# Half of a softmax column sum moved from TensorE matmuls to one VectorE reduce, and a cast moved in the layer-norm pass

## The chip, the cores and the metric

The kernel runs on all eight NeuronCores of one Trainium2 chip. Each core takes one of the eight batch elements and runs the same program on it; the cores exchange nothing. The metric is the device time of the slowest core in microseconds (us).

## The reference

Each core has one x of 4096 tokens by 2048 features. With 16 heads of 128 features:

```
xn   = layernorm(x)
q,k,v = xn Wq' + bq + lora, ...            # rank-16 updates
s    = q k' * 128**-0.5                     # per head, 4096 x 4096
attn = softmax(s)                           # exp, divided by its sum over the keys
a    = attn v
out  = x + (a Wo' + bo + lora) + alpha * (sign(layernorm(xn)*gamma + beta) sign(W - rowmean(W))' + bias)
```

The part that matters is the softmax: each query needs the sum of exp over all 4096 keys.

## The kernel before

The kernel is a chain of blocks, each with its own semaphores, and every engine executes its instructions in the order in which they are written.

**Block 1, the layer norms.** 32 iterations over tiles of 128 tokens. In each, `stats_pass` (lines 239 to 262) runs twice, once on `xf` (the tile of x) and once on `xn32` (the normalised tile). It is a chain between VectorE (DVE) and ScalarE (ACT): reduce_sum (L239), two small products (L241, L243), a Square with accumulation on ACT (L248) whose element output goes to the scratch tile `abf`, then a product, Ln and Exp on ACT, and one more product. Between the two passes DVE writes `xn32` (L297) and casts it to bfloat16 in `xnbf` (L302). TensorE (PE) transposes `xnbf` (L319, L330), later `abf` when it holds the signs (L342, L355), and DVE copies the transposes out.

**Block 2** makes q, k and v. **Blocks 4a and 4b** are the two output projections. The change doesn't touch them.

**Block 3, attention.** It loops over 16 heads, and in a head over 8 chunks of 512 queries (`qc`); 128 chunks in all. Scores are kept transposed: keys on partitions, queries along the row. There are NT = 32 blocks of 128 keys, taken two at a time as 16 groups. For each group:

- PE makes two score blocks of 128x512 into a PSUM bank of `sg3` (L685, function `emit_S`), three groups ahead;
- ACT takes the exp of both blocks at once (L705) into `pT2[qsl]`, which holds the 32 blocks of a chunk one after the other, 512 elements of bfloat16 each;
- PE multiplies the two blocks with the values into `avp[qsl]` (L715).

After the 16 groups PE makes the first three score groups of the next chunk. Then come 32 matmuls with a column of ones as weights (L732), one for each key block. They add up, in the other `avp` bank, the exps over all keys: a row of 512 sums. DVE takes the reciprocal (L740) into `rec2` and copies the unnormalised result to `obuf` (L744).

Then `emit_normalize(pending)` is written for the chunk before this one: PE waits for `sumfree`, which is the reciprocal just issued, and spreads the older reciprocals over 128 partitions with an fp32 matmul of one row (L573, two records); DVE multiplies (L578) into `ostg`; and ACT waits for that product to issue the store (L582). The exps of the next chunk are written behind this wait on ACT.

At a head's end no scores are made ahead. PE transposes the next head's values (L597), and ACT squares its keys and queries for a bound on the scores (L616, L621, L625).

Of the kernel before, what the change touches and what calls it, by code (L numbers as in the profile page):

```python
# [9 lines left out]
BF16 = mybir.dt.bfloat16  # L10
AF = mybir.ActivationFunctionType
ALU = mybir.AluOpType
AX = mybir.AxisListType
# [21 lines left out]
def build_nc(T, D):  # L35
# [3 lines left out]
    NT = T // 128  # L39
# [9 lines left out]
    nc = bass.Bass("TRN2", target_bir_lowering=False)  # L49
# [41 lines left out]
    ones_bfc = nc.alloc_sbuf_tensor("ones_bfc", [128, 1], BF16)  # L91
# [10 lines left out]
    def S(name):  # L102
        if name not in sems:
            sems[name] = Sem(nc, name)
        return sems[name]
# [9 lines left out]
    xf = [es_p1.enter_context(nc.sbuf_tensor(f"xf{i}", [128, D], F32)) for i in range(2)]  # L115
    xn32 = es_p1.enter_context(nc.sbuf_tensor("xn32", [128, D], F32))
    xnbf = es_p1.enter_context(nc.sbuf_tensor("xnbf", [128, D], BF16))
    abf = es_p1.enter_context(nc.sbuf_tensor("abf", [128, D], BF16))
# [107 lines left out]
    with nc.Block() as block:  # L226
        @block.sync
        def _(sync):
            ldx = [S("p1_ldx0"), S("p1_ldx1")]
            dv = S("p1_dv")  # L230
            ac = S("p1_ac")
            pe = S("p1_pe")
            sta = S("p1_sta")
            evA = S("p1_evA")
            evB = S("p1_evB")
            xf_last = {}

            def stats_pass(src, act_dv_wait=None):
                v_sum = dv.inc(nc.vector.reduce_sum(stat[:, 0:1], src, axis=AX.X))  # L239
                nc.vector.wait_ge(dv.h, v_sum)  # L240
                v_mu = dv.inc(nc.vector.tensor_scalar_mul(stat[:, 2:3], stat[:, 0:1], INV_D))  # L241
                nc.vector.wait_ge(dv.h, v_mu)
                v_nm = dv.inc(nc.vector.tensor_scalar_mul(stat[:, 3:4], stat[:, 2:3], -1.0))  # L243
                nc.scalar.wait_ge(pe.h, pe.v)
                if act_dv_wait is not None:
                    nc.scalar.wait_ge(dv.h, act_dv_wait)
                nc.scalar.wait_ge(dv.h, v_nm)
                a_sq = ac.inc(nc.scalar.activation(abf.ap(), src, AF.Square,  # L248
                                                   bias=stat[:, 3:4],
                                                   accum_out=stat[:, 1:2]))  # L250
                nc.vector.wait_ge(ac.h, a_sq)
                v_var = dv.inc(nc.vector.tensor_scalar_mul(stat[:, 4:5], stat[:, 1:2], INV_D))
                nc.scalar.wait_ge(dv.h, v_var)
                a_ln = ac.inc(nc.scalar.activation(stat[:, 7:8], stat[:, 4:5], AF.Ln,
                                                   bias=EPS))
                nc.scalar.wait_ge(ac.h, a_ln)
                a_r = ac.inc(nc.scalar.activation(stat[:, 5:6], stat[:, 7:8], AF.Exp,
                                                  scale=-0.5))
                nc.vector.wait_ge(ac.h, a_r)
                v_nmr = dv.inc(nc.vector.tensor_scalar(  # L260
                    stat[:, 6:7], stat[:, 2:3], stat[:, 5:6], -1.0, ALU.mult, ALU.mult))
                return v_nmr, a_sq
# [20 lines left out]
            for t in range(NT):  # L283
                sl = t % 2
                if t + 1 < NT:
# [6 lines left out]

                nc.vector.wait_ge(ldx[sl].h, ldx[sl].v)
                nc.scalar.wait_ge(ldx[sl].h, ldx[sl].v)
                v_nmr, a_sq1 = stats_pass(xf[sl].ap())
                nc.vector.wait_ge(dv.h, v_nmr)
                v_xn = dv.inc(nc.vector.tensor_scalar(  # L297
                    xn32.ap(), xf[sl].ap(), stat[:, 5:6], stat[:, 6:7],
                    ALU.mult, ALU.add))
                xf_last[t] = (v_xn, a_sq1)  # L300
                nc.vector.wait_ge(dv.h, v_xn)
                v_xnbf = dv.inc(nc.vector.tensor_copy(xnbf.ap(), xn32.ap()))  # L302
                v_nmr2, _ = stats_pass(xn32.ap(), act_dv_wait=v_xn)
                nc.vector.wait_ge(dv.h, v_nmr2)
                v_u = dv.inc(nc.vector.tensor_scalar(
                    xn32.ap(), xn32.ap(), stat[:, 5:6], stat[:, 6:7],
# [20 lines left out]
                if NCH > 8:  # L327
                    nc.tensor.wait_ge(evB.h, evB.v)
                    for j in range(8, NCH):
                        ins = nc.tensor.transpose(ptrB[:, (j - 8) * 128:(j - 7) * 128],  # L330
                                                  xnbf[:, j * 128:(j + 1) * 128], ident[:])
                        if j == NCH - 1:
                            pe.inc(ins)
                    nc.vector.wait_ge(pe.h, pe.v)
                    evB.inc(nc.vector.tensor_copy(
                        xn_v[:, 8:NCH, t * 128:(t + 1) * 128],
                        ptrB[:].rearrange("p (c n) -> p c n", n=128)[:, 0:NCH - 8, :]))

                nc.tensor.wait_ge(ac.h, a_s)
                nc.tensor.wait_ge(evA.h, evA.v)  # L340
# [11 lines left out]
                if NCH > 8:  # L352
                    nc.tensor.wait_ge(evB.h, evB.v)
                    for j in range(8, NCH):
                        ins = nc.tensor.transpose(ptrB[:, (j - 8) * 128:(j - 7) * 128],  # L355
                                                  abf[:, j * 128:(j + 1) * 128], ident[:])
                        if j == NCH - 1:
                            pe.inc(ins)
                    nc.vector.wait_ge(pe.h, pe.v)
                    evB.inc(nc.vector.tensor_copy(  # L360
                        aac_v[:, 8:NCH, (t % 2) * 128:(t % 2) * 128 + 128],
                        ptrB[:].rearrange("p (c n) -> p c n", n=128)[:, 0:NCH - 8, :]))

                if t % 2 == 1:
                    nc.scalar.wait_ge(evA.h, evA.v)
# [155 lines left out]
    es_p3 = ExitStack()  # L521
# [4 lines left out]
    pT2 = [es_p3.enter_context(nc.sbuf_tensor(f"pT{i}", [128, NT * 512], BF16)) for i in range(2)]  # L526
# [3 lines left out]
    negc2 = [es_p3.enter_context(nc.sbuf_tensor(f"negc{i}", [128, 1], F32)) for i in range(2)]  # L530
    rec2 = [es_p3.enter_context(nc.sbuf_tensor(f"rec2{i}", [1, 512], F32)) for i in range(2)]
    obuf = [es_p3.enter_context(nc.sbuf_tensor(f"obuf{i}", [128, 512], F32)) for i in range(2)]
    ostg = [es_p3.enter_context(nc.sbuf_tensor(f"ostg{i}", [128, 512], BF16)) for i in range(2)]
    sg3 = [es_p3.enter_context(nc.psum_tensor(f"sg3{i}", [128, 1024], F32)) for i in range(3)]
    avp = [es_p3.enter_context(nc.psum_tensor(f"avp{i}", [128, 512], F32)) for i in range(2)]

    with nc.Block() as block:
        @block.sync
        def _(sync):
# [3 lines left out]
            pe = S("p3_pe")  # L543
            dv = S("p3_dv")
            ac = S("p3_ac")
# [12 lines left out]
            def take_bank():  # L558
                b = rot["i"] % 3
                rot["i"] += 1  # L560
                for (sem, val) in bank_waits[b]:
                    nc.tensor.wait_ge(sem.h, val)
                bank_waits[b] = []
                return b
# [93 lines left out]
            for h in range(H):  # L658
                sl = h % 2
# [17 lines left out]
                for qc in range(NQC):  # L677
                    qsl = qc % 2
                    q0 = qc * 512

                    def emit_S(g, dstv, dstb, qq0):
                        b = take_bank()
                        for j in range(2):
                            kt = 2 * g + j
                            ins = nc.tensor.matmul(  # L685
                                sg3[b][:, j * 512:(j + 1) * 512],
                                kT_b[sl][:, kt * 128:(kt + 1) * 128],
                                qT_b[sl][:, qq0:qq0 + 512],
                                start=True, stop=True, skip_group_check=True)
                            if j == 1:  # L690
                                pe.inc(ins)
                        dstv.append(pe.v)
                        dstb.append(b)
# [6 lines left out]
                    for g in range(NKG):  # L700
# [12 lines left out]
                        for j in range(2):  # L713
                            kt = 2 * g + j
# [3 lines left out]
                                start=(kt == 0), stop=(kt == NT - 1),  # L718
                                skip_group_check=True))
                        if g + 3 < NKG:  # L720
                            emit_S(g + 3, s_done, s_bank, q0)
                    if qc + 1 < NQC:
                        s_done_cur, s_bank_cur = [], []
                        for g0 in range(min(3, NKG)):
                            emit_S(g0, s_done_cur, s_bank_cur, (qc + 1) * 512)
                    osl = 1 - qsl
                    if sumfree:
                        nc.tensor.wait_ge(dv.h, sumfree)
                    if avfree[osl]:
                        nc.tensor.wait_ge(dv.h, avfree[osl])  # L730
                    for kt in range(NT):
                        pe.inc(nc.tensor.matmul(  # L732
                            avp[osl][0:1, 0:512], ones_bfc.ap(),
                            pT2[qsl][:, kt * 512:(kt + 1) * 512],
                            start=(kt == 0), stop=(kt == NT - 1),
                            skip_group_check=True))
                    av_done = pe.v
                    av_done_slot[qsl] = pe.v
                    nc.vector.wait_ge(pe.h, av_done)
# [370 lines left out]
```

## Time and profile before

| | us |
|---|---|
| median of the three runs | 9374.33 |
| the three runs | 9447.39, 8890.06, 9374.33 |
| the profiled execution, time | 8890.06 |
| the profiled execution, span of its slowest core (core 5) | 8888.5 |
| fastest and slowest core of that execution | 8878.9, 8888.5 |
| TensorE busy, share of the span | 73% |
| ScalarE busy, share of the span | 28% |
| VectorE busy, share of the span | 24% |

The span is the time from a core's first to its last instruction. Busy shares are averages over blocks with different limits, so a block is read on its own: where its chunks repeat, the timeline of one chunk shows which wait ends last. "Idle before ... <-" names what released an engine. Matmuls overlap in the pipeline, so a row of n matmuls in the timeline gives their spacing better than the mean duration of one.

### The profile page before, as it was taken

The page shows a single profiled execution, that of the slowest core. Times are in us where ns is not written, and L with a number is a line of the kernel's source. Part 1 is how long each engine was busy: PE and PEld are TensorE (multiplying, and loading weights), DVE is VectorE, ACT ScalarE, POOL GpSimd, SP SyncE. Part 2 cuts the span into 40 slices and gives each one's busy share as a digit, 9 for nine tenths or more (in the row PEclk, how much of TensorE's full clock was granted, in tenths as well). Part 3 has the DMA queues.
Part 4 walks back from the last instruction along what each step waited for, and adds up shares of the span by engine and source line. Part 5 has one row for each costly group of instructions (what it writes and reads, how often), then busy time and mean ns, then how long its engine had stood idle before and what let it go on. Part 6 is the DMA issues. An engine that isn't in the chain of part 4 may idle for free. (4 is left out here: it accounts for less than half of the span.)

```text
span 8888.5 us, 73427 instructions; the slowest of 8 cores (8878.9 to 8888.5 us)
## 1 busy us (share of the span) xinstructions
PE 6511.8 (73%) x27064; PEld 2541.4 (29%) x27064; DVE 2114.5 (24%) x2142; ACT 2505.2 (28%) x2455; POOL 3.7 (0%) x17
## 2 busy tenths in 40 slices
PE   1111588888888777777777777777778776897399
PEld 0111233333333222222222222222222222333143
DVE  3666311111111111111111111111111112112533
ACT  1222100000000444454444444444444443000100
POOL 0000000000000000000000000000000000000000
PEclk9999989889889888888888888888888887898699
DMA  1111111111111000000000000000000001443344
GB/s 34 62 62 62 48 56 51 55 57 51 55 55 43 31 18 18 19 4 18 18 18 5 18 18 18 16 7 18 18 18 4 18 4 52 163 152 116 109 173 149
DMA packets 171885, 425.33 MB, mean 48 GB/s; under 512 B 26005, under 2 KB 107925, under 8 KB 142869
## 3 DMA queue, kind: packets, MB, share of 16 engines
q1 hardware_dynamic: 80922, 269.60, 9.2%
q10 hardware_dynamic: 90624, 151.02, 4.6%
q8 instruction: 235, 3.85, 0.2%
q14 instruction: 104, 0.85, 0.0%
HBM read 269.58 MB, written 150.99 MB: 47 GB/s over the span
## 5 line engine op out<-in xcount | busy, mean ns | idle before, releaser
L705 ACT ACTIVATE pT<-sg,negc 128x1024 bf16<-128x1024 f32 x2048 | 2109.4, 1134 | 1959.8 <-DVE ostg L578 1775.2
L715 PE MATMUL avp<-pT,vh 128*128 128x512 bf16 x4096 | 1374.6, 420 | 420.5 <-ACT pT L705 416.8
L685 PE MATMUL sg<-qT,kT 128*128 128x512 bf16 x4096 | 1333.6, 421 | 0.0
L740 DVE RECIPROCAL rec<-avp 1x512 f32<-1x512 f32 x128 | 428.3, 3346 | 3478.0 <-PE avp L732 3478.0
L732 PE MATMUL avp<-pT,ones_bfc 128*1 128x512 bf16 x4096 | 904.6, 379 | 0.0
L482 PE MATMUL pgA<-xn_fm,wT 128*128 128x512 bf16 x3072 | 728.0, 400 | 25.2 <-DVE wT L467 25.2
L482 PE MATMUL pgB<-xn_fm,wT 128*128 128x512 bf16 x3072 | 726.8, 399 | 25.2 <-DVE wT L467 25.2
L715 PEld LDWEIGHTS avp<-pT,vh 128*128 128x128 bf16 x4096 | 335.1, 104 | 1406.2 <-issue 1336.5
L685 PEld LDWEIGHTS sg<-qT,kT 128*128 128x128 bf16 x4096 | 433.4, 106 | 606.5 <-issue 219.1
L573 PE MATMUL avp<-rec,ones_f32r 1*128 1x512 f32 x256 | 235.6, 1019 | 457.0 <-DVE rec L740 457.0
L616 ACT ACT_TABLE_LOAD x1 | 1.3, 1283 | 1878.7 <-DMA qT<-s_qT 1878.7
L732 PEld LDWEIGHTS avp<-pT,ones_bfc 128*1 128x1 bf16 x4096 | 333.3, 84 | 560.7 <-issue 54.2
L872 PE MATMUL pa<-woT,o_sp 128*128 128x512 bf16 x2048 | 465.8, 381 | 7.9 <-ACT oBs L854 7.9
L1039 PE MATMUL pf<-swT,a_sp 128*128 128x512 bf16 x2048 | 466.2, 381 | 1.1 <-DVE swT L1006 1.1
L482 PEld LDWEIGHTS pgA<-xn_fm,wT 128*128 128x128 bf16 x3072 | 307.1, 102 | 437.3 <-issue 122.2
L482 PEld LDWEIGHTS pgB<-xn_fm,wT 128*128 128x128 bf16 x3072 | 306.9, 102 | 436.4 <-issue 120.7
L342 PE MATMUL ptrA<-ident,abf 128*128 128x128 bf16 x256 | 32.4, 306 | 400.3 <-ACT abf L313 400.3
L319 PE MATMUL ptrA<-ident,xnbf 128*128 128x128 bf16 x256 | 32.4, 307 | 324.7 <-DVE xnbf L302 324.7
L872 PEld LDWEIGHTS pa<-woT,o_sp 128*128 128x128 bf16 x2048 | 190.3, 98 | 275.6 <-issue 65.0
L1039 PEld LDWEIGHTS pf<-swT,a_sp 128*128 128x128 bf16 x2048 | 190.3, 98 | 243.1 <-issue 32.8
L460 PE MATMUL ptrW<-ident,wbf 128*128 128x128 bf16 x768 | 88.6, 287 | 179.5 <-DVE wbf L451 134.2
L621 PE MATMUL sg<-sq,ones_bfc 128*1 128x512 bf16 x256 | 126.2, 540 | 106.4 <-ACT sq L616 93.0
(122 smaller groups left out, 3121.6 us busy)
## 6 DMA issues: line engine op xcount, KB each, us to landing
xf<-x SPq DMA_DIRECT2D x32, 1024.0 KB, 4.9
x_sp<-x SPq DMA_DIRECT2D x32, 1024.0 KB, 6.7
out<-res ACTq DMA_DIRECT2D x64, 512.0 KB, 3.2
ord<-out SPq DMA_DIRECT2D x32, 1024.0 KB, 6.7
out<-res4b ACTq DMA_DIRECT2D x64, 512.0 KB, 4.1
s_a<-a_acc ACTq DMA_DIRECT2D x16, 1024.0 KB, 5.1
wbuf<-wq SPq DMA_DIRECT2D x16, 1024.0 KB, 5.4
wbuf<-wk SPq DMA_DIRECT2D x16, 1024.0 KB, 5.4
```

The lines of the kernel that those rows point to most:

```text
L319: ins = nc.tensor.transpose(ptrA[:, j * 128:(j + 1) * 128], xnbf[:, j * 128:(j + 1) * 128], ident[:])
L460: ins = nc.tensor.transpose(ptrW[:, j * 128:(j + 1) * 128], wbf[sl][:, (half + j) * 128:(half + j + 1) * 128], ident[:])
L482: pe.inc(nc.tensor.matmul(pg[:, k * 512:(k + 1) * 512], wT[sl][:, ic * 128:(ic + 1) * 128], xn_fm[:, ic * T + tc * 512: ic * T + (tc + 1) ...
L573: pv = pe.inc(nc.tensor.matmul(avp[pqsl][:], ones_f32r.ap(), rec2[pqsl][0:1, :], start=True, stop=True))
L621: pe.inc(nc.tensor.matmul(sg3[b][0:1, 0:512], ones_bfc.ap(), sq3b[psl][:, tc * 512:(tc + 1) * 512], start=True, stop=True))
L685: ins = nc.tensor.matmul(sg3[b][:, j * 512:(j + 1) * 512], kT_b[sl][:, kt * 128:(kt + 1) * 128], qT_b[sl][:, qq0:qq0 + 512], start=True, s ...
L705: e = ac.inc(nc.scalar.activation(pT2[qsl][:, g * 1024:(g + 1) * 1024], sg3[s_bank[g]][:], AF.Exp, bias=negc2[sl].ap()))
L715: pe.inc(nc.tensor.matmul(avp[qsl][:], vh2[sl][:, kt * 128:(kt + 1) * 128], pT2[qsl][:, kt * 512:(kt + 1) * 512], start=(kt == 0), stop=(k ...
L732: pe.inc(nc.tensor.matmul(avp[osl][0:1, 0:512], ones_bfc.ap(), pT2[qsl][:, kt * 512:(kt + 1) * 512], start=(kt == 0), stop=(kt == NT - 1), ...
L740: v_rec = dv.inc(nc.vector.reciprocal(rec2[qsl][0:1, :], avp[osl][0:1, 0:512]))
L872: pe.inc(nc.tensor.matmul(pa[psl][:, ocs * 512:(ocs + 1) * 512], o_sp[sl][:, ic * 512 + tt * 128: ic * 512 + tt * 128 + 128], woT[:, ic * ...
L1039: pe.inc(nc.tensor.matmul(pf[psl][:, ocs * 512:(ocs + 1) * 512], a_sp[sl][:, ic * 512 + tt * 128: ic * 512 + tt * 128 + 128], swT[:, ic * ...
```

## The change

In block 1 `stats_pass` gets its scratch tile and its waits as arguments. The first pass still squares into `abf`, the second now into `xnbf`. ACT waits for the last transposes that read the tile in question, no longer for all PE work issued so far. The second pass is now written ahead of the cast of `xn32` to `xnbf`, and the cast waits for the second Square.

In block 3 a VectorE instruction is added for each chunk. It waits for the chunk's last exp, reads the first 16 of the 32 blocks of `pT2[qsl]` and adds them elementwise over the blocks into `psum_part[qsl]` (128 partitions by 512, bfloat16). The access pattern has the block index innermost: 16 elements that lie 512 elements (1,024 bytes) apart are summed to one output, 512 times. The 32 matmuls of L732 become 16, for the blocks 16 to 31. Behind them PE waits for the reduce, and one more matmul with the column of ones adds `psum_part`.

```diff
-                v_nmr2, _ = stats_pass(xn32.ap(), act_dv_wait=v_xn)
+                v_nmr2, a_sq2 = stats_pass(xn32.ap(), xnbf.ap(), act_dv_wait=v_xn,
+                                           act_pe_wait=xnbf_free[0], dv_wait=v_xn)
                 nc.vector.wait_ge(dv.h, v_xn)
+                nc.vector.wait_ge(ac.h, a_sq2)
                 v_xnbf = dv.inc(nc.vector.tensor_copy(xnbf.ap(), xn32.ap()))
...
+                    NTH = NT // 2
+                    nc.vector.wait_ge(ac.h, ac.v)
+                    with nc.allow_low_precision(reason="..."):
+                        v_part = dv.inc(nc.vector.tensor_reduce(
+                            psum_part[qsl].ap(),
+                            pT2[qsl].ap().rearrange("p (kt q) -> p q kt", q=512)[:, :, 0:NTH],
+                            axis=AX.X, op=ALU.add))
                     osl = 1 - qsl
                     if sumfree:
                         nc.tensor.wait_ge(dv.h, sumfree)
                     if avfree[osl]:
                         nc.tensor.wait_ge(dv.h, avfree[osl])
-                    for kt in range(NT):
+                    for kt in range(NTH, NT):
                         pe.inc(nc.tensor.matmul(
                             avp[osl][0:1, 0:512], ones_bfc.ap(),
                             pT2[qsl][:, kt * 512:(kt + 1) * 512],
-                            start=(kt == 0), stop=(kt == NT - 1),
+                            start=(kt == NTH), stop=False,
                             skip_group_check=True))
+                    nc.tensor.wait_ge(dv.h, v_part)
+                    pe.inc(nc.tensor.matmul(
+                        avp[osl][0:1, 0:512], ones_bfc.ap(), psum_part[qsl].ap(),
+                        start=False, stop=True, skip_group_check=True))
```

## Rows read from the trace of the kernel before

**Rows 1.** The page: span, then busy us, share and instructions of each engine.

```profile
span 8888.5 us, 73427 instructions; the slowest of 8 cores (8878.9 to 8888.5 us)
PE 6511.8 (73%) x27064; PEld 2541.4 (29%) x27064; DVE 2114.5 (24%) x2142; ACT 2505.2 (28%) x2455; POOL 3.7 (0%) x17
```

**Rows 2.** Windows, the attention block: length, busy us and count by engine, PE clock.

```profile
2923.00:7504.00 4581.00, 3560.13 (x13293) 1229.52 (x13291) 777.88 (x714) 2227.01 (x2123) 0.00 (x0) 0.85 0.04 14
```

**Rows 3.** Waits of ACT in the attention block: us in total, times, longest.

```profile
ACT pT L705 <- DVE ostg L578: 1775.2, 111, 16.4
ACT sq L616 <- DVE ostg L578: 183.1, 13, 14.9
ACT pT L705 <- PE sg L685: 179.6, 333, 9.4
```

**Rows 4.** Timeline at one chunk's end: start, us, engine, line, count, idle before.

```profile
5015.66 1.18 ACT L705 ACTIVATE pT<-sg,negc 128x1024 bf16<-128x1024 f32 x1
...
5016.98 0.59 PE L715 MATMUL avp<-pT,vh 128*128 128x512 bf16 x2 [0.41 <-ACT pT L705]
...
5017.41 1.46 PE L685 MATMUL sg<-qT,kT 128*128 128x512 bf16 x6
...
5018.80 7.07 PE L732 MATMUL avp<-pT,ones_bfc 128*1 128x512 bf16 x32
5025.97 3.35 DVE L740 RECIPROCAL rec<-avp 1x512 f32<-1x512 f32 x1 [27.82 <-PE avp L732]
5029.25 0.62 DVE L744 COPY obuf<-avp 128x512 f32<-128x512 f32 x1
...
5029.46 1.77 PE L573 MATMUL avp<-rec,ones_f32r 1*128 1x512 f32 x2 [3.60 <-DVE rec L740]
5031.41 0.69 DVE L578 TENSOR_TENSOR ostg<-obuf,avp 128x512 bf16<-128x512 f32 x1 [1.54 <-PE avp L573]
5032.17 0.33 ACTq L582 DMA_DIRECT2D s_o<-ostg  x1
5032.66 1.11 ACT L705 ACTIVATE pT<-sg,negc 128x1024 bf16<-128x1024 f32 x1 [15.82 <-DVE ostg L578]
```

**Rows 5.** Timeline of VectorE: reciprocals of consecutive chunks.

```profile
3398.37 3.35 DVE L740 RECIPROCAL rec<-avp 1x512 f32<-1x512 f32 x1 [27.55 <-PE avp L732]
...
3432.42 3.35 DVE L740 RECIPROCAL rec<-avp 1x512 f32<-1x512 f32 x1 [27.65 <-PE avp L732]
```

**Rows 6.** Timeline at a head's end, the same columns.

```profile
5173.49 11.16 ACT L705 ACTIVATE pT<-sg,negc 128x1024 bf16<-128x1024 f32 x11 [0.50 <-PE sg L685]
...
5185.31 7.07 PE L732 MATMUL avp<-pT,ones_bfc 128*1 128x512 bf16 x32
...
5192.49 3.35 DVE L740 RECIPROCAL rec<-avp 1x512 f32<-1x512 f32 x1 [26.26 <-PE avp L732]
```

**Rows 7.** Groups by line: count, busy us, mean ns of one, idle before.

```profile
L732 PE MATMUL avp<-pT,ones_bfc 128*1 128x512 bf16 x4096 | 904.6, 379 | 0.0
L573 PE MATMUL avp<-rec,ones_f32r 1*128 1x512 f32 x256 | 235.6, 1019 | 457.0 <-DVE rec L740 457.0
```

**Rows 8.** Groups by line, VectorE: reduces, a cast, the reciprocal.

```profile
L239 DVE TENSOR_REDUCE stat<-xf 128x1 f32<-128x2048 f32 x32 | 72.8, 2276 | 5.8 <-DMA xf<-x 5.8
L630 DVE TENSOR_REDUCE mxs<-mxp 1x1 f32<-1x8 f32 x32 | 4.8, 149 | 3.3
L302 DVE CAST xnbf<-xn 128x2048 bf16<-128x2048 f32 x32 | 39.3, 1227 | 3.3
L740 DVE RECIPROCAL rec<-avp 1x512 f32<-1x512 f32 x128 | 428.3, 3346 | 3478.0 <-PE avp L732 3478.0
```

**Rows 9.** Timeline after a chunk's restart; two PE rows before the clock rises.

```profile
5034.83 1.06 PE L685 MATMUL sg<-qT,kT 128*128 128x512 bf16 x2
...
5040.40 0.59 PE L715 MATMUL avp<-pT,vh 128*128 128x512 bf16 x2
```

**Rows 10.** Timeline: L573 of a chunk in which the clock is low throughout.

```profile
5282.33 2.04 PE L573 MATMUL avp<-rec,ones_f32r 1*128 1x512 f32 x2 [3.60 <-DVE rec L740]
```

**Rows 11.** Timeline in block 1, around the cast.

```profile
406.13 1.34 DVE L297 TENSOR_SCALAR xn<-xf,stat 128x2048 f32<-128x2048 f32 x1
407.57 1.23 DVE L302 CAST xnbf<-xn 128x2048 bf16<-128x2048 f32 x1
...
408.72 2.28 DVE L239 TENSOR_REDUCE stat<-xn 128x1 f32<-128x2048 f32 x1
409.05 1.01 PE L319 MATMUL ptrA<-ident,xnbf 128*128 128x128 bf16 x8 [9.90 <-DVE xnbf L302]
409.86 1.06 PE L330 MATMUL ptrB<-ident,xnbf 128*128 128x128 bf16 x8
```

**Rows 12.** Groups by line, block 1: the VectorE products that follow the second statistics.

```profile
L309 DVE TENSOR_TENSOR xn<-xn,gb_g 128x2048 f32<-128x2048 f32 x32 | 73.3, 2292 | 3.7 <-DVE xn L305 0.5
L305 DVE TENSOR_SCALAR xn<-xn,stat 128x2048 f32<-128x2048 f32 x32 | 43.1, 1346 | 3.8 <-DVE stat L260 0.5
L324 DVE COPY xn_fm<-ptrA 128x1024 bf16<-128x1024 bf16 x32 | 21.9, 684 | 0.0
```

More of the change, by code:

```diff
@@ L236, in _, with stats_pass @@
             xf_last = {}
-            def stats_pass(src, act_dv_wait=None):
+            abf_free = [0]
+            xnbf_free = [0]
+            def stats_pass(src, scratch, act_dv_wait=None, act_pe_wait=None,
+                           dv_wait=None):
+                if dv_wait is not None:
+                    nc.vector.wait_ge(dv.h, dv_wait)
                 v_sum = dv.inc(nc.vector.reduce_sum(stat[:, 0:1], src, axis=AX.X))
@@ L243, in stats_pass @@
                 v_nm = dv.inc(nc.vector.tensor_scalar_mul(stat[:, 3:4], stat[:, 2:3], -1.0))
-                nc.scalar.wait_ge(pe.h, pe.v)
+                if act_pe_wait is not None:
+                    nc.scalar.wait_ge(pe.h, act_pe_wait)
                 if act_dv_wait is not None:
@@ L247, in stats_pass @@
                 nc.scalar.wait_ge(dv.h, v_nm)
-                a_sq = ac.inc(nc.scalar.activation(abf.ap(), src, AF.Square,
+                a_sq = ac.inc(nc.scalar.activation(scratch, src, AF.Square,
                                                    bias=stat[:, 3:4],
@@ L294, in _ @@
                 nc.scalar.wait_ge(ldx[sl].h, ldx[sl].v)
-                v_nmr, a_sq1 = stats_pass(xf[sl].ap())
+                v_nmr, a_sq1 = stats_pass(xf[sl].ap(), abf.ap(),
+                                          act_pe_wait=abf_free[0])
                 nc.vector.wait_ge(dv.h, v_nmr)
@@ L337, in _ @@
                         ptrB[:].rearrange("p (c n) -> p c n", n=128)[:, 0:NCH - 8, :]))
+                xnbf_free[0] = pe.v
                 nc.tensor.wait_ge(ac.h, a_s)
@@ L362, in _ @@
                         ptrB[:].rearrange("p (c n) -> p c n", n=128)[:, 0:NCH - 8, :]))
+                abf_free[0] = pe.v
                 if t % 2 == 1:
@@ L532, in build_nc @@
     obuf = [es_p3.enter_context(nc.sbuf_tensor(f"obuf{i}", [128, 512], F32)) for i in range(2)]
+    psum_part = [es_p3.enter_context(nc.sbuf_tensor(f"psum_part{i}", [128, 512], BF16)) for i in range(2)]
     ostg = [es_p3.enter_context(nc.sbuf_tensor(f"ostg{i}", [128, 512], BF16)) for i in range(2)]
@@ L725, in _ @@
                             emit_S(g0, s_done_cur, s_bank_cur, (qc + 1) * 512)
+                    NTH = NT // 2
+                    nc.vector.wait_ge(ac.h, ac.v)
+                    with nc.allow_low_precision(reason="bf16 partial of softmax sums; fp32 accum inside the reduce and in the final PSUM accumulation"):
+                        v_part = dv.inc(nc.vector.tensor_reduce(
+                            psum_part[qsl].ap(),
+                            pT2[qsl].ap().rearrange("p (kt q) -> p q kt", q=512)[:, :, 0:NTH],
+                            axis=AX.X, op=ALU.add))
                     osl = 1 - qsl
```

## The prediction

> **What bounds the kernel now.** I read the page first. The span is 8888.5 us, PE is busy for 73% of it, and neither ACT nor DVE passes 28% [rows 1]. That looks like a kernel limited by TensorE, so that matmuls taken away would be time gained. An average over blocks can't decide this, so I cut out the attention block with the windows view: 4581 us, over half of the span, with PE busy for 3560 us (78%), ACT 2227 us and DVE 778 us [rows 2]. No engine is full there. Something serial must run between them.
>
> The waits of ACT say what. ACT stood 1775.2 us before exps in 111 places, released each time by the product `ostg` of L578 [rows 3], 16 us a time. The timeline shows one such stretch link by link [rows 4]. Take t0 = 5016.84, the end of the chunk's last exp (5015.66 + 1.18). PE starts its last two value matmuls at 5016.98, makes six score matmuls, and runs the 32 sum matmuls from 5018.80 to 5025.87. The reciprocal starts at 5025.97. PE waits for it and starts L573 at 5029.46. The product starts at 5031.41, the store is issued at 5032.17, and the next exp starts at 5032.66. ACT idles for the whole 15.82 us, because the store's wait stands ahead of the exps in its queue. Then 16 exps follow, and the same again. Reciprocals of neighbouring chunks are 34.05 us apart [rows 5].
>
> So a chunk is a loop of exps, tail, exps, tail, and all of the tail is on the path. Its first part, from t0 to the reciprocal, is what the change edits: 5025.97 - 5016.84 = **9.13 us**. At a head's end there are no scores to make ahead. There the last exp ends at 5173.49 + 11.16 = 5184.65 and the reciprocal starts at 5192.49 [rows 6], so the part is **7.84 us**. There are 112 chunks of the first kind and 16 of the second.
>
> **The change, part by part.**
>
> *Matmuls removed.* 32 sum matmuls become 17 for each chunk. By the group row they take 904.6 / 4096 = 0.221 us each [rows 7], so 15 x 128 x 0.221 = 424 us of PE work goes. It is work on the path today. It is worth all of this only if nothing else in the tail ends later.
>
> *The reduce added.* It can't start before t0, since it waits for the last exp, although it reads only blocks written much earlier. It begins about 0.14 us after t0, the gap that PE shows behind an exp [rows 4]. It reads 16 x 512 = 8192 elements in each partition. The reduce rows give the rate for elements that lie side by side: (2276 - 149) / (2048 - 8) = 1.043 ns for each, plus 0.14 us fixed [rows 8]. At that rate it would last 8192 x 1.043 + 140 = 8.68 us. That is already more than the 7.07 us of all 32 matmuls it partly replaces, because in one matmul of 0.221 us PE adds 128 x 512 elements, and DVE at that rate 128 x 212.
>
> *How much slower a stepped read is.* No row of DVE reads elements 1,024 bytes apart, so this price is unknown. The bound from below is the cast, 1227 / 2048 = 0.60 ns an element [rows 8], which would give 5.1 us. It would be a gain, and I keep it as a rival. The bound from above is the slowest element rate of any large DVE row, the reciprocal's (3346 - 140) / 512 = 6.26 ns [rows 8]. That is 51 us and would add some 5,500 us. It is another operation, on one partition and from PSUM, so I give it almost no weight. In between, the reduce's own 1.043 ns is the nearest row. But the cast shows that two neighbouring fp32 values, 8 bytes, can be fetched in 1.2 ns; a stepped read uses 2 bytes of what such a fetch could bring and has to fetch again for every element. I judge that fetches set the pace then, between 1 and 2 of the reduce's element times, nearer to two. I take 1.7: 8192 x 1.043 x 1.7 + 140 = **14.66 us**. Two full element times give 17.2 us.
>
> The Trainium skill has a page on it, Vector Engine (DVE) Microarchitecture Reference, section 5.2, Measured stream behaviour on trn2: a source stream that hops at every element is given there as 1.73 ns a column instead of 1.05, for 4-byte elements in another operation. By that figure the reduce would be an estimate of 14.3 us and the whole sum some 45 us lower than mine. No row here shows a stepped read, so the trace neither agrees nor disagrees.
>
> *The tail after.* PE meanwhile does its value and score matmuls and only 16 sum matmuls. It is done near 5018.80 + 16 x 0.221 = 5022.3, and waits for the reduce until 5016.84 + 0.14 + 14.66 + 0.14 = 5031.8. The gap behind DVE (0.14) is that between the reciprocal's end and L573 [rows 4]. Then comes one matmul. After 9.5 us without work PE is at the lower clock: after a shorter pause, before 5034, pairs of 128x512 matmuls take 1.06 us against 0.59 us later [rows 9]. A pair is one spacing and one duration, with spacings of 512 columns at 1.2 and 2.4 GHz (0.43 and 0.21), so a single one takes 0.63 us. With 0.10 us to the reciprocal [rows 4], the part from t0 is 0.14 + 14.66 + 0.14 + 0.63 + 0.10 = 15.67 us.
>
> - 112 chunks: (15.67 - 9.13) x 112 = 732 us.
> - 16 heads' ends: (15.67 - 7.84) x 16 = 125 us. There all that PE did in the tail is covered by the reduce too.
> - L573 at the low clock throughout: its two records are busy 235.6 / 128 = 1.84 us in the mean [rows 7], after a pause of only 3.6 us. Where PE is wholly at the low clock they take 2.04 us [rows 10]. (2.04 - 1.84) x 128 = 26 us.
>
> Everything behind the reciprocal is unchanged, and the queue behind the wait moves with it: L573, the product, the store, the next exps. The next chunk's first groups are computed at the low clock today too [rows 9], so the longer pause adds nothing there. DVE has room: 15 us more in a period of some 40 us.
>
> *Block 1.* The cast keeps its 1.23 us, and it only moves on the same serial DVE chain: today it sits between L297 and the second reduce while ACT has nothing to do [rows 11], afterwards between the second statistics and L305, where ACT has nothing to do either. PE's transposes of `xnbf` start later but take 2 us (409.05 to 410.92) and are covered by L305, L309 and L311 (1.35 + 2.29 + 2.29 = 5.9 us), which DVE does before it copies them out [rows 11, 12]. The new ACT waits ask for transposes whose copies DVE has made long before. Zero; if the cover were gone, 32 x 2 us = 64 us.
>
> **Sum.** 8888.5 + 732 + 125 + 26 = 9771.5 of span, and with the 1.6 us by which the time of that execution is longer (8890.06), about **9770 us**, 9.9% above it. The median of the three runs was 9374.33 us, 5.4% above the profiled one, and one and the same program gave both. The sum is against the profiled execution; this spread is why my high end stands beyond the sum's.
>
> **The rivals.**
>
> *Stepping is free* (chance 0.2, no measurable change). The reduce lasts 8.68 us. For it: it reads 2-byte elements and writes only one for 16. The tail's part is 0.14 + 8.68 + 0.14 + 0.50 + 0.10 = 9.56 us: +0.43 x 112 + 1.72 x 16 + 26 = 102 us, 8990 us. The 424 us of matmuls would be gone and replaced almost exactly by waiting. The deciding point is a reduce of 9.8 us, at which the loss reaches 2%.
>
> *The reduce runs two elements at a time* (0.06, faster). This is the one that ends on the other side. The cast's rate gives 5.1 us, and PE would again end last: the gain is the removed matmuls, 15 x 0.221 = 3.3 us x 128 = 424 us, 8465 us. Against it: the reduce rows, fp32 and side by side, show one element where the cast shows two. It decides where the reduce is below about 7 us. The Trainium skill, VectorE: DVE Perf Modes, section The perf-mode tier table, says of `tensor_reduce` that it has one element a cycle for bfloat16 too; by that this rival falls. The trace agrees for fp32 only (2276 ns for 2048 elements).
>
> *Stepping costs more than two element times* (0.1, slower). Nothing bounds it firmly. At 2.5 the reduce takes 21.5 us and the time is 9770 + 6.84 x 128 = 10650 us.
>
> *My forecast, 1.3 to 2 element times* (0.64). At 1.3 the reduce lasts 11.3 us: 9770 - 3.41 x 128 = 9335. At 2 it lasts 17.2 us: 9770 + 2.56 x 128 = 10100. Its own range is 9330 to 10150.
>
> **Chances and range.** A measurement of this kernel tells about 2% from no change. Faster 0.06, within 2% 0.2, slower 0.74. The range leaves out the first and most of the rival beyond two element times: 8950 to 10250.
>
> **What would show it right or wrong.** The changed kernel's DVE should have 128 reduces of 128x512 from 128x8192 elements. Their mean is the whole question: 14.7 us, 8.7 or 5.1. The reciprocal should start 0.9 us after each reduce ends, and PE should show about 9.5 us of waiting for the reduce before its 17th sum matmul. ACT's wait for L578 should grow from 16 to 22 us a chunk, the chunk from 34 to about 40.5 us. Block 1 should be as long as before. I would be wrong if the reduce's rate is not between 1.3 and 2 element times, or if the clock of the exps' stretch changed by much.

## The result and the profile after

The changed kernel is slower. The ratio to the kernel before is 1.083, with a 95% interval of 1.079 to 1.087. Its profiled execution took 9640.52 us, with a span of 9639.0 us on its slowest core, against 8890.06 and 8888.5 us. Both kernels also have executions in which half of the cores, or all, show a lower granted clock (medians over all executions: 9925.65 and 9231.06 us), so the ratio and everything below compare executions, or cores, without it.

The page's first lines of the changed kernel, as in [rows 1]:

```profile
span 9639.0 us, 69592 instructions; the slowest of 8 cores (9624.0 to 9639.0 us)
PE 6075.6 (63%) x24701; PEld 2382.5 (25%) x25144; DVE 3896.8 (40%) x2270; ACT 2501.7 (26%) x2455; POOL 3.7 (0%) x17
```

436 us of busy TensorE time went and 1782 us of busy VectorE time came, while the span grew by 750.5 us. The 436 us are a little too many: this trace has 24701 matmul records to 25144 weight loads, so 443 matmuls are missing from it. None of them is a sum matmul; those went from 904.6 us to 462.6 + 74.7, 367 us less. No engine is fuller than 63%, so the busy shares alone still tell nothing. The groups by line (busy us, mean ns of one, idle time before) show the new instruction, and the matmul behind it with the wait:

```profile
L742 DVE TENSOR_REDUCE psum_part<-pT 128x512 bf16<-128x8192 bf16 x128 | 1783.5, 13934 | 2315.1 <-ACT pT L718 2315.1
L758 PE MATMUL avp<-psum_part,ones_bfc 128*1 128x512 bf16 x128 | 74.7, 584 | 1122.3 <-DVE psum_part L742 1122.3
L752 PE MATMUL avp<-pT,ones_bfc 128*1 128x512 bf16 x2048 | 462.6, 379 | 0.1
L586 PE MATMUL avp<-rec,ones_f32r 1*128 1x512 f32 x256 | 261.0, 1121 | 457.0 <-DVE rec L764 457.0
```

The reduce takes 13.93 us. PE now waits 1122.3 us for it, 8.8 us in each chunk, which is three times what the sum matmuls became shorter. One chunk's end in the timeline, the same place as in [rows 4] (start, us, engine, line, count, idle before):

```profile
5005.67 11.17 ACT L718 ACTIVATE pT<-sg,negc 128x1024 bf16<-128x1024 f32 x11 [0.59 <-PE sg L698]
...
5016.94 13.95 DVE L742 TENSOR_REDUCE psum_part<-pT 128x512 bf16<-128x8192 bf16 x1 [18.62 <-ACT pT L718]
...
5018.80 3.61 PE L752 MATMUL avp<-pT,ones_bfc 128*1 128x512 bf16 x16
5031.03 0.59 PE L758 MATMUL avp<-psum_part,ones_bfc 128*1 128x512 bf16 x1 [8.62 <-DVE psum_part L742]
5031.72 3.35 DVE L764 RECIPROCAL rec<-avp 1x512 f32<-1x512 f32 x1 [0.84 <-PE avp L758]
...
5038.68 3.12 ACT L718 ACTIVATE pT<-sg,negc 128x1024 bf16<-128x1024 f32 x3 [21.84 <-DVE ostg L591]
```

The last exp ends at 5016.84, and PE is done with its 16 matmuls at 5022.4. The reciprocal starts at 5031.72, 14.88 us behind the exp instead of 9.13. ACT's waits show the same for all chunks (us in total, times, longest), to be read beside [rows 3]:

```profile
ACT pT L718 <- DVE ostg L591: 2425.0, 111, 22.2
ACT sq L629 <- DVE ostg L591: 327.8, 15, 21.9
```

16.0 us have become 21.8 us in each of 111 places. At a head's end the stretch from the last exp to the reciprocal is 14.84 us in the mean, against 7.84. Does that account for everything? From the first reciprocal to the last it is 4547.2 us before (2949.36 to 7496.51) and 5296.3 after (2948.97 to 8245.28), so 749.1 us more, which is nearly the whole change of the span. The stretches give 111 x 5.74 + 16 x 7.00 = 749 us. The loss is in this one place.

### The profile page after: what moved, and what is told of

It is laid out like the page before. It is cut to its first block and busy times, and to the rows that moved or that the text cites. A ratio compares the mean times of both kernels' runs of the same rounds, so it can differ in the third digit from the quotient of the medians.

```text
span 9639.0 us, 69592 instructions; the slowest of 8 cores (9624.0 to 9639.0 us)
## 1 busy us (share of the span) xinstructions
PE 6075.6 (63%) x24701; PEld 2382.5 (25%) x25144; DVE 3896.8 (40%) x2270; ACT 2501.7 (26%) x2455; POOL 3.7 (0%) x17
## 5 line engine op out<-in xcount | busy, mean ns | idle before, releaser
L742 DVE TENSOR_REDUCE psum_part<-pT 128x512 bf16<-128x8192 bf16 x128 | 1783.5, 13934 | 2315.1 <-ACT pT L718 2315.1
L728 PE MATMUL avp<-pT,vh 128*128 128x512 bf16 x3984 | 1323.4, 414 | 445.0 <-ACT pT L718 436.0
L698 PE MATMUL sg<-qT,kT 128*128 128x512 bf16 x4000 | 1294.3, 416 | 10.5 <-DVE negc L661 5.3
L758 PE MATMUL avp<-psum_part,ones_bfc 128*1 128x512 bf16 x128 | 74.7, 584 | 1122.3 <-DVE psum_part L742 1122.3
L494 PE MATMUL pgA<-xn_fm,wT 128*128 128x512 bf16 x3000 | 704.1, 397 | 41.8 <-DVE wT L479 34.2
L586 PE MATMUL avp<-rec,ones_f32r 1*128 1x512 f32 x256 | 261.0, 1121 | 457.0 <-DVE rec L764 457.0
L752 PE MATMUL avp<-pT,ones_bfc 128*1 128x512 bf16 x2048 | 462.6, 379 | 0.1
L914 DVE TENSOR_TENSOR res<-pa,x_sp 128x1024 f32<-128x1024 f32 x64 | 78.4, 1225 | 489.1 <-PE pa L906 465.6
```

The lines of the kernel that those rows point to most:

```text
L494: pe.inc(nc.tensor.matmul(pg[:, k * 512:(k + 1) * 512], wT[sl][:, ic * 128:(ic + 1) * 128], xn_fm[:, ic * T + tc * 512: ic * T + (tc + 1) ...
L586: pv = pe.inc(nc.tensor.matmul(avp[pqsl][:], ones_f32r.ap(), rec2[pqsl][0:1, :], start=True, stop=True))
L698: ins = nc.tensor.matmul(sg3[b][:, j * 512:(j + 1) * 512], kT_b[sl][:, kt * 128:(kt + 1) * 128], qT_b[sl][:, qq0:qq0 + 512], start=True, s ...
L728: pe.inc(nc.tensor.matmul(avp[qsl][:], vh2[sl][:, kt * 128:(kt + 1) * 128], pT2[qsl][:, kt * 512:(kt + 1) * 512], start=(kt == 0), stop=(k ...
L742: v_part = dv.inc(nc.vector.tensor_reduce(psum_part[qsl].ap(), pT2[qsl].ap().rearrange("p (kt q) -> p q kt", q=512)[:, :, 0:NTH], axis=AX. ...
L752: pe.inc(nc.tensor.matmul(avp[osl][0:1, 0:512], ones_bfc.ap(), pT2[qsl][:, kt * 512:(kt + 1) * 512], start=(kt == NTH), stop=False, skip_g ...
```

## The experiments

The theory: everything between a chunk's last exp and its reciprocal is on the path, and the reduce has made that stretch longer. The rivals: the matmuls taken away had been worth nothing; the reduce is slow for another reason than its read pattern; it is what it does to the clock or to the other engines.

**The removed matmuls alone.**

```diff
-                    for kt in range(NT):
+                    for kt in range(NT // 2 - 1, NT):
...
-                            start=(kt == 0), stop=(kt == NT - 1),
+                            start=(kt == NT // 2 - 1), stop=(kt == NT - 1),
```

> The kernel before with 17 of the 32 sum matmuls for each chunk and nothing in their place; the sums lack the first 15 key blocks. It prices the removed matmuls alone. Theory (the tail is wholly on the path, and 15 x 0.221 = 3.3 us of it go in each of 128 chunks): 424 us less than before, about 8465 us against 8890, ratio 0.952; the stretch from the last exp's end to the reciprocal falls from 9.13 to 5.8 us. Rival (the matmuls are not what the exps wait for, or the shorter busy stretch costs as much by the clock): within 1% of before.

The profiled execution has a span of 8490.3 us, and the ratio to the fastest run of the kernel before on that chip is 8491.85 / 8892.49 = 0.955. One chunk's end:

```profile
5054.97 12.23 ACT L705 ACTIVATE pT<-sg,negc 128x1024 bf16<-128x1024 f32 x12 [0.59 <-PE sg L685]
...
5069.16 3.83 PE L732 MATMUL avp<-pT,ones_bfc 128*1 128x512 bf16 x17
5073.10 3.35 DVE L740 RECIPROCAL rec<-avp 1x512 f32<-1x512 f32 x1 [23.81 <-PE avp L732]
```

5073.10 - 5067.20 = 5.90 us, against 5.8 expected. So the matmuls taken away are worth 400 us; 424 were expected. The stretches became 411 us shorter in sum, and the time from a reciprocal to the next exp 12 us longer. The changed kernel gives the 400 us back and loses 750 us more.

**The same number of elements, side by side.** This kernel adds up the wrong exps.

```diff
-                            pT2[qsl].ap().rearrange("p (kt q) -> p q kt", q=512)[:, :, 0:NTH],
+                            pT2[qsl].ap()[:, 0:NTH * 512].rearrange("p (q kt) -> p q kt", kt=NTH),
```

> The changed kernel, whose reduce reads the same 8192 elements of each partition side by side (16 neighbours to one output); it adds up the wrong elements. Theory (only the stepped read makes the reduce 13.93 us long): the reduce takes 8.68 us, and the stretch up to the reciprocal 14.87 - 5.25 = 9.6 us; time 9639 - 5.25 x 128 = about 8965 us, ratio to before 1.009. Rival (a reduce with 512 outputs or with bfloat16 is slow in any order): still near 13.9 us and 9639 us, ratio 1.083.

The reduce by its line (durations in ns: least, median, most), on core 6:

```profile
L742 DVE TENSOR_REDUCE psum_part<-pT x128: 8685/8686/8689, 2930.7 to 7567.9; 128x512 bf16<-128x8192 bf16 x128
```

8.69 us, and 9.6 us up to the reciprocal. Cores 4 to 7 took 8963 to 8977 us, and the fastest execution 8979.17, ratio 1.010. So the stepped read costs 5.25 us a chunk, 662 of the 750 us (9639.0 less the 8977.3 us of the slowest of those four cores). The rest, about 88 us, would be lost even with a free step: a reduce of 8.7 us put in the place of 3.3 us of matmuls.

**The same reduce, issued where its data is ready.**

```diff
+                        if g == NKG // 2 - 1:
+                            nc.vector.wait_ge(ac.h, e)
...
+                            v_part = dv.inc(nc.vector.tensor_reduce(
+                                psum_part[qsl].ap(), ..., axis=AX.X, op=ALU.add))
                         nc.tensor.wait_ge(ac.h, e)
...
-                    nc.vector.wait_ge(ac.h, ac.v)
...
-                        v_part = dv.inc(nc.vector.tensor_reduce(
```

> The changed kernel with the same reduce written behind the exp of group 7, the last that makes what it reads, instead of behind group 15. Theory (the place is what puts the reduce on the path): it starts 8 exps earlier, 8 x 1.01 = 8.1 us, and ends 5.9 us behind the last exp; the stretch up to the reciprocal is then about 6.7 us (PE ends its 16 sum matmuls at 5.6 and waits shortly), 8.2 us less than the changed kernel: 9639 - 8.2 x 128 = about 8590 us, ratio to before 0.966. Rival (a 14 us reduce beside the exps and matmuls slows them down or is slowed down itself by reading the tile that ACT writes): the exps or the reduce get longer, and the time stays above 8890.

The end of a head's last chunk (timeline, core 0):

```profile
4995.23 14.09 DVE L725 TENSOR_REDUCE psum_part<-pT 128x512 bf16<-128x8192 bf16 x1 [9.63 <-ACT pT L718]
4998.98 4.18 ACT L718 ACTIVATE pT<-sg,negc 128x1024 bf16<-128x1024 f32 x4
5003.83 3.61 PE L753 MATMUL avp<-pT,ones_bfc 128*1 128x512 bf16 x16
5009.46 0.38 PE L759 MATMUL avp<-psum_part,ones_bfc 128*1 128x512 bf16 x1 [2.01 <-DVE psum_part L725]
...
5009.94 3.35 DVE L765 RECIPROCAL rec<-avp 1x512 f32<-1x512 f32 x1 [0.63 <-PE avp L759]
```

The reduce starts 7.93 us ahead of the last exp's end (5003.16) and takes 14.13 us in the mean, 0.2 more than behind it. The reciprocal comes 6.8 us behind the last exp; 6.7 were expected. Cores 0 to 3 took 8532 to 8549 us, ratio 0.96: the slow instruction, unchanged, makes the kernel 4% faster than before instead of 8% slower. (In the fastest execution of all eight cores the slowest took 8643.26 us, ratio 0.972.) Place alone is worth 1,100 us. The rival of mutual slowing is worth 0.2 us a chunk on the reduce and nothing on the exps: their stretches, from a chunk's first exp to its last, are 65 us shorter in sum than in the kernel before (2181 against 2246).

**Half as many blocks in the reduce, in the changed kernel's place.**

```diff
-                    NTH = NT // 2
+                    NTH = NT // 4
```

> The changed kernel with the reduce over 8 blocks instead of 16, in the same place; PE sums 24 blocks and one partial. Theory (duration goes by the elements read, 1.684 ns each): the reduce takes 4096 x 1.684 + 140 = 7.04 us; PE ends its 24 sum matmuls at 1.96 + 5.3 = 7.3 us behind the last exp, about when the reduce ends (7.3); the stretch is about 8.0 us against 9.13 before: 112 x 1.1 = 125 us less, at the heads' ends 8.0 against 7.84, a total near 8770 us, ratio 0.986. Rival (the cost is a fixed one for each reduce or each wait, not the elements): the time stays at or above before.

```profile
L742 DVE TENSOR_REDUCE psum_part<-pT x128: 7109/7139/7183, 2934.7 to 7302.4; 128x512 bf16<-128x4096 bf16 x128
```

7.14 us, and 7.87 us up to the reciprocal. Cores 4 to 7 took 8693 to 8703 us, and the fastest execution 8706.38, ratio 0.979. So the cost goes by the elements, to within 0.1 us (7.04 were expected), and the split that the change chose lies on the wrong side of the balance: with 8 blocks DVE and PE end together, with 16 DVE ends 8.6 us late. The time was about 70 us below the expectation. From the first reciprocal to the last it is 4367.6 us, 179.6 less than before. The stretches give 140 of them, where 122 had been counted. The time from a reciprocal to the next exp gives 19 (the matmuls of L586 take 215.5 us, against 235.6 for L573 before) and the exps' stretches 20; I had left both as they were.

**What a stepped read costs, measured by itself.** Six reduces at the end of block 1, where the other engines rest.

```diff
+            for i, (n, ap) in enumerate([
+                (1, xn_fm[:, 0:8192].rearrange("p (q k) -> p q k", k=16)),
...
+                (8, xn_fm[:, 0:65536].rearrange("p (q k s) -> p q k s", k=16, s=8)[:, :, :, 0]),
...
+                (512, xn_fm[:, 0:8192].rearrange("p (k q) -> p q k", q=512)),
```

> The changed kernel with six more reduces at the end of block 1, each over 8192 bfloat16 elements of a partition with 16 innermost and 512 outputs; the inner elements lie 1, 2, 4, 8, 64 and 512 elements apart (2 to 1,024 bytes; for 64 the outputs come in eight runs of 64). Theory (a read that finds its neighbours in the same short stretch of memory is at the full rate, and one that hops every time pays a further 0.6 element times): 8.7 us for 2, 4 and perhaps 8 bytes, 13.9 us for 128 and 1,024 bytes, with 16 bytes on the one side or the other. Rival (the price is in what block 3 does at the same time, as ACT and PE use the tile): the 1,024-byte one takes 8.7 us here, where only DVE works. Together they add some 70 us to the time.

They run in the order written; from four timeline queries (start, us, count), core 0:

```profile
969.39 8.68 DVE L396 TENSOR_REDUCE abf<-xn_fm 128x512 bf16<-128x8192 bf16 x1
986.96 8.69 DVE L396 TENSOR_REDUCE abf<-xn_fm 128x512 bf16<-128x8192 bf16 x1
995.75 14.49 DVE L396 TENSOR_REDUCE abf<-xn_fm 128x512 bf16<-128x8192 bf16 x1
1010.34 27.77 DVE L396 TENSOR_REDUCE abf<-xn_fm 128x512 bf16<-128x8192 bf16 x2
```

The first row is the step of one element. The second row is the third reduce (four elements, 8 bytes), which is as fast; so is the one between them (two elements), which fits between 978.1 and 986.96. The fourth, 16 bytes apart, starts at 995.75 and takes 14.49 us. The last two, 128 and 1,024 bytes apart, take 13.83 us each. The rival falls: the price is there without any other engine at work. In block 3 the reduce takes 0.1 us more.

> The changed kernel with six VectorE instructions at the end of block 1: three bfloat16 reduces over 8192 elements whose reads go in runs of 2, 4 and 8 neighbours and then hop 1,024 bytes; one fp32 reduce over 2048 elements 512 bytes apart; a bfloat16 copy of 2048 elements read 1,024 bytes apart, and the same copy read side by side. Theory (what is paid is a hop that leaves 8 bytes used by less than all of it): runs of 4 and 8 at 8.7 us, runs of 2 at 8.7 to 11 us; the fp32 reduce, which also hops at every element, 1.684 x 2048 + 140 = 3.6 us against 2.28 side by side; the stepped copy about 3.5 us against 0.69. Rival (the price goes with the distance of the hop): runs of 4 and 8 still dearer than 8.7 us.

```diff
+            for r in (2, 4, 8):
...
+                        xn_fm[:, 0:8192].rearrange("p (k q r) -> p q k r", q=512 // r, r=r),
+                        axis=AX.XY, op=ALU.add))
...
+                xn32[:, 0:128], gb_g[:, 0:2048].rearrange("p (k q) -> p q k", q=128),
...
+                abf[:, 0:2048].rearrange("p (q k) -> p q k", k=4),
+                xn_fm[:, 0:2048].rearrange("p (k q) -> p q k", q=512)))
```

The groups by line, core 0; the three of L389 are runs of 8, 4 and 2 elements, from the top:

```profile
L389 DVE TENSOR_REDUCE abf<-xn_fm 128x64 bf16<-128x8192 bf16 x1 | 8.7, 8686 | 0.1
L389 DVE TENSOR_REDUCE abf<-xn_fm 128x128 bf16<-128x8192 bf16 x1 | 8.7, 8685 | 0.1
L389 DVE TENSOR_REDUCE abf<-xn_fm 128x256 bf16<-128x8192 bf16 x1 | 8.7, 8676 | 0.0
L394 DVE TENSOR_REDUCE xn<-gb_g 128x128 f32<-128x2048 f32 x1 | 3.6, 3578 | 0.1
L398 DVE COPY abf<-xn_fm 128x2048 bf16<-128x2048 bf16 x1 | 2.3, 2272 | 0.1
L402 DVE COPY abf<-xn_fm 128x2048 bf16<-128x2048 bf16 x1 | 0.7, 694 | 0.1
```

A hop of 1,024 bytes is free as soon as two neighbouring bfloat16 elements are read between hops. The fp32 reduce, one element and then a hop, pays as much for each element as the bfloat16 one: (3578 - 140) / 2048 = 1.68 ns. The stepped copy takes 2.27 us against 0.69. It lost the pace of the copy read side by side, but at 1.04 ns an element it does not pay the further 0.64 ns that the reduce pays, so my expectation of 3.5 us for it was wrong. The two probes together: wherever the reduce ran at the full rate, at least every second element lay within 8 bytes of the one before it; wherever it was slow, the step was 16 bytes or more at every element. Why the step of 16 bytes is the slowest of all, no run here tells.

**Block 1's part alone.** The changed kernel with block 3 as it was before the change.

> The kernel before with block 1's part of the change alone (the second Square into the other tile, the cast behind the second statistics). Theory (the cast costs the same 1.23 us at either place, and a hand-over to it overlaps): block 1 is some 5 us shorter, as it was in the changed kernel, and the total within 0.2% of 8890 us. Rival (the later transposes or the new waits hold a tile up): block 1 longer by up to 64 us.

The span was 8886.5 us against 8888.5 before. From the first statistics reduce to the end of the last `a_acc` copy, core 5 took 833.8 us (133.29 to 967.07) against 838.5 before (137.05 to 975.55), so 4.7 us less, as expected, and the other cores show the same. The span shows 2 us of them, which is no more than the spread between cores.

**A version without the long instruction.** 15 additions replace the reduce, one behind each exp from the second on, and two matmuls remain of the 32.

```diff
+                        if g >= 1:
+                            nc.vector.wait_ge(ac.h, e)
+                            if g >= 2:
+                                nc.vector.wait_ge(dv.h, v_acc)
+                            v_acc = dv.inc(nc.vector.tensor_tensor(
+                                acc2[qsl].ap(),
+                                pT2[qsl][:, 0:1024] if g == 1 else acc2[qsl].ap(),
+                                pT2[qsl][:, g * 1024:(g + 1) * 1024], ALU.add))
```

> A version meant to beat both: behind each exp DVE adds the 1024 new columns to a running bfloat16 tile with tensor_tensor (15 adds of 128x1024 for each chunk), and PE sums only that tile with two matmuls. All 32 sum matmuls are covered. Theory (DVE work that is spread under the exps is free, and the tail holds only the last add): an add takes about 0.7 us, under the 1.01 us of an exp; the stretch from the last exp to the reciprocal falls from 9.13 to about 2.7 us (two value and six score matmuls 1.96, two sum matmuls, the hand-over) and at heads' ends from 7.84 to about 1.7: 8890 - 6.4 x 112 - 6.1 x 16 = about 8080 us, ratio 0.909. Rival (the adds don't keep pace with the exps, or PE falls to the low clock in the exps because its busy stretch is gone): the chunk's exps get longer and the ratio stays above 0.94.

A chunk's end (timeline, core 0):

```profile
5036.10 13.16 ACT L718 ACTIVATE pT<-sg,negc 128x1024 bf16<-128x1024 f32 x13 [0.16 <-PE sg L698]
...
5049.44 0.69 DVE L726 TENSOR_TENSOR acc<-acc,pT 128x1024 bf16<-128x1024 bf16 x1 [0.31 <-ACT pT L718]
5049.84 1.46 PE L698 MATMUL sg<-qT,kT 128*128 128x512 bf16 x6
5051.23 0.59 PE L754 MATMUL avp<-acc,ones_bfc 128*1 128x512 bf16 x2
5051.93 3.35 DVE L761 RECIPROCAL rec<-avp 1x512 f32<-1x512 f32 x1 [1.80 <-PE avp L754]
```

2.67 us from the last exp (5049.26) to the reciprocal, as expected, and 0.69 us an add. The fastest execution took 8051.14 us against 8891.32 for the kernel before on that chip, ratio 0.906. DVE spends 1330 us on the sums here (1920 adds of 0.69 us) and 1783.5 on the changed kernel's reduces, but here it does so under the exps, which still follow each other at 1.00 us. This version changes the operation, its place and the matmuls at once, so it doesn't price each of them. It also rounds the running sum to bfloat16 after every addition; what that does to the accuracy was not measured.

**The store on another queue.** In the changed kernel:

```diff
-                nc.scalar.wait_ge(dv.h, v_os)
-                sto3[pqsl].dinc(nc.scalar.dma_start(
+                sync.wait_ge(dv.h, v_os)
+                sto3[pqsl].dinc(sync.dma_start(
...
+            sync.wait_ge(sto3[0].h, sto3[0].v)
+            sync.wait_ge(sto3[1].h, sto3[1].v)
```

> The changed kernel with the store of the normalised chunk (and its wait for the product) issued by SP instead of ACT. Theory (the exps behind the store's wait are what puts the whole tail on the path): ACT takes the three exps whose scores lie ready during the tail, and behind the tail PE can go on at once; about 3 us a chunk go, 112 x 3 = 340 us, to about 9300 us, ratio to before 1.046. Rival (PE's order alone holds the chunks apart): within 1% of the changed kernel, ratio 1.08.

Cores 4 to 7 took 9405 to 9417 us, and the fastest execution 9418.09, 222 us less than the changed kernel, where 340 were expected. The timeline (core 4) shows the three exps inside the tail, and what my expectation had left out:

```profile
5000.68 3.12 ACT L718 ACTIVATE pT<-sg,negc 128x1024 bf16<-128x1024 f32 x3 [1.32 <-PE sg L698]
...
5014.26 3.35 DVE L764 RECIPROCAL rec<-avp 1x512 f32<-1x512 f32 x1 [0.84 <-PE avp L758]
...
5021.18 0.63 PE L728 MATMUL avp<-pT,vh 128*128 128x512 bf16 x1 [1.39 <-DVE ostg L591]
...
5022.82 1.11 ACT L718 ACTIVATE pT<-sg,negc 128x1024 bf16<-128x1024 f32 x1 [19.02 <-PE sg L698]
```

PE has its own wait for the product, because the value matmuls need the bank that it reads. The fourth exp starts 8.6 us behind the reciprocal; in the changed kernel it is 10.3 (three exps from 5038.68, then the next at 5042.06). So most of the tail is held by the order of PE's work, and the store's wait adds 1.8 us a chunk.

> Both edits, the running adds and the store on SP. Theory: the three exps ahead fit into what is left of the tail (2.7 + 3.35 + 2 us), so the two gains add up: about 8080 - 340 = 7740 us, ratio 0.87. Rival (the running adds of the next chunk, which now start under the tail, stand ahead of the reciprocal or the product on DVE, or the other way round): less than half of the second gain.

With both edits, cores 0 to 3 of one execution took 7837 to 7849 us, ratio 0.88 to the kernel before; the fastest execution of all eight cores took 7937.16 us, ratio 0.893. By those four cores it is about 200 us below the running adds alone, nearly all of the 222 us, and 100 above the expectation, which had counted the same 3 us a chunk for the store. The rival, less than half of the second gain, did not occur.

## Why the prediction was right, point by point

The time was forecast at 9770 us; the profiled execution took 9640.52, and the difference is 130 us. Five things are to be compared.

- **The path.** Right. The tail of each chunk bounds the block, and what is taken from it or added to it shows nearly in full in the span: -411 us of stretches gave -398 us (half_sums), +76 gave +79 (adjacent, core 6 in both), and +749 gave +750.5 (the change).
- **The reduce's length.** The mis-sized term: 13.93 us against 14.66. I had put 1.7 element times by judgement, where (13934 - 140) / 8192 = 1.684 ns was measured, 1.61 of them. The difference is 0.73 x 128 = 93 of the 130 us. The Trainium skill's figure (Vector Engine (DVE) Microarchitecture Reference, section 5.2), 1.73 ns for a stream that hops at every element, was nearer, with an estimate of 14.3 us; the measurement decides, and it is 0.05 ns lower. My reason for the choice, that the share of used bytes in a fetch sets the pace, is not what the runs show: with a step of 8 bytes a quarter is used and the rate is full, and with 16 bytes it is slower than with 1,024. So the number came near, but not for that reason, and its nearness is luck.
- **The hand-overs.** I had 0.14 us ahead of the reduce and 0.14 + 0.63 + 0.10 behind it; 5016.94 - 5016.84 = 0.10 and 5031.72 - 5030.89 = 0.83 were measured. That is 0.08 x 128 = 10 us.
- **The clock.** L573 (now L586) was to take 2.04 us a chunk at the low clock, 26 us in all, and did (261.0 / 128). The time from a reciprocal to the next exp became 21 us longer in sum. But I had put the exps' stretches at no change, and they became 21 us shorter in sum (2225 us against 2246). While the clock is low, the exps of a chunk's start wait for PE and follow each other at up to 1.7 us; at the high clock they follow at 1.00. The time at the low clock inside these stretches fell from 6.2 us a chunk to 5.6. PE had stood waiting for the reduce when the clock fell, 8.5 us behind the last exp in the mean and no longer 12.4, and it rose again 5.5 us behind the next chunk's first exp and no longer 6.3. So L573 was sized rightly, and what it cost was cancelled by a gain that the sum left out. That is 26 us, and with the 93 and the 10 nearly all of the 130.
- **Block 1.** Put at zero; 4.7 us shorter, and nothing to be seen of it in the total.

One restart of the exps in each kernel, up to where the clock rises (windows, as in [rows 2], before and after; the stretches differ from chunk to chunk):

```profile
5032.66:5039.99 7.33, 5.97 (x15) 2.09 (x16) 0.00 (x0) 5.88 (x6) 0.00 (x0) 0.50 0.05 18
5038.68:5043.22 4.54, 2.80 (x7) 1.19 (x9) 0.00 (x0) 4.24 (x4) 0.00 (x0) 0.50 0.08 29
```

The rivals: a free step would have given 8990 us by the forecast, and the kernel that reads side by side gave 8979, so that case was sized rightly and only did not occur. Its deciding point was not: by the forecast's own sum the loss reaches 2% with a reduce of 9.3 us, not 9.8. Nothing hung on it. Two elements at a time did not occur either: in probe2 a plain copy of bfloat16 runs at 0.34 ns an element and the reduce at 1.04, which agrees with what the Trainium skill says of `tensor_reduce` (VectorE: DVE Perf Modes, The perf-mode tier table). The granted clock fell from 0.880 to 0.824 in the mean of the span. This goes with PE's longer waits and is no further cost: beside L586 it took nothing, as the exps' stretches became shorter.

## What to carry to other kernels

Ask of an instruction that is to relieve another engine when it can end, before how much it relieves: here 14 us of VectorE work in each chunk cost 750 us behind the last exp, and the same work brought 350 us when it began eight exps earlier. In a loop where no engine is full, cut out one period in the timeline and add up the links between the last instruction of the busy stretch and the first of the next; each microsecond put there is paid once a period. Spread side work in small pieces behind the instructions that make its input, with neighbours innermost in the read, and issue long work as soon as its data is there, not where its result is used.

## What the runs showed of the hardware

- A VectorE reduce of bfloat16 from SBUF takes, beside a fixed 0.14 us (an estimate from the two reduce rows of [rows 8]), 1.04 ns an element with steps of 2, 4 or 8 bytes, 1.75 ns ((14491 - 140) / 8192) with 16 bytes, and 1.67 to 1.68 ns with 128 and 1,024 bytes, with 16 elements to an output. With 8 to an output (quarter) it is 1.71 ns ((7140 - 140) / 4096).
- The price falls away when two neighbours are read between hops (8.68 us for 8192 elements), and it is per element, not per byte: fp32 elements hopping singly pay 1.68 ns too.
- A copy whose read hops at every element took 2.27 us for 2048 bfloat16 elements against 0.69 side by side. It falls to one element in 1.04 ns and pays nothing beyond that.
- A 14 us reduce that reads one part of a tile while ACT writes the other and PE reads it became 0.2 us longer (14.13 us against 13.93).
- A `tensor_tensor` add of 1024 bfloat16 columns took 0.69 us under the exps, and the exps still followed each other at 1.00 us.
